# One transformer block with top-k routing, eight experts and an FP4 feed-forward: layer norms spread over four engines, Silu in place of Tanh in three units, new instruction orders

## What was changed

The centring of the norms ahead of the mixing and of the router (`n1B`, `n2B`) was a subtract-and-multiply on VectorE, one instruction for each tile. Now VectorE computes only `shift = -mean * rstd`, and ScalarE computes `rstd * x + shift` (`n1c`, `n2c`). In units 0 to 4 of the feed-forward the two VectorE operations for each tile are replaced by `shift` (`fS`) on VectorE, the scaling on ScalarE (`fn`), and a multiplication with 1 + cb and an addition of sb on GpSimd over all tiles of a unit (`fm`). In units 5, 6 and 7 ScalarE computes Silu itself, so that one of VectorE's two products for each tile falls away; units 0 to 4 keep Tanh. Code to put expert sums on two other engines is there but its list, `FAR_SUM`, is empty. `yo` lies in the memory of `n1T`. All four orders are new; the filler matmuls go from 66 to 32. Only the first and last lines of TensorE's order are shown.

```diff
+BY_SILU = (5, 6, 7)
+
+FAR_NORM = (0, 1, 2, 3, 4)
+
+FAR_SUM = ()
...
-modh.0.0-1 mod.0.0-1 spare.9.0 hT.0.0 spare.3.1 hr.0.0 wT.0.0 spare.1.2 srow.0.0 wM.0.0 scol.0.0 spare.16.3
-place.0.0 spare.2.4 hT.1.0 spare.3.5 hr.1.0 perm.0.0-1 srow.1.0 spare.4.6 scol.1.0 spare.1.7 n1.0.0 spare.3.8
...
-spare.10.12 h2T.7.0 dn.4.1 gu.7.0 hqT.5.0 hqT.6.0 spare.2.13 dn.5.0 spare.4.14 dn.6.0 hqT.7.0 spare.3.15 dn.7.0
+mod.0.0 modh.0.1 modh.0.0 mod.0.1 spare.7.0 hT.0.0 hr.0.0 wT.0.0 srow.0.0 wM.0.0 scol.0.0 spare.11.1 place.0.0
+hT.1.0 hr.1.0 perm.0.0-1 srow.1.0 scol.1.0 spare.2.2 n1.0.0 inproj.0.3 mix.0.0 inproj.0.0-2 hT.2.0-1 place.1.0
...
+h2T.6.0 down.4.6 dn.3.0 down.4.7 hqT.4.0-1 gu.6.0 dn.4.0 spare.9.3 h2T.7.0 dn.4.1 gu.7.0 hqT.5.0 hqT.6.0 dn.5.0
+spare.3.4 dn.6.0 hqT.7.0 dn.7.0
...
+                elif kind == "fm":
+                    _, half, first, tiles = UNITS[a]
+                    fs, span, k = ffa[:, a % 2, 0:tiles, :], slice(first, first + tiles), N_FM[(kind, a, i)]
+                    pool.wait_ge(fn_ready, N_FN[("fn", a, 0)])
+                    pool.wait_ge(mod_rows[1], 16)
+                    nc.gpsimd.tensor_tensor(fs, fs, mod_r[:, span, CB, :], ALU.mult).then_inc(fm_step, 1)
+                    pool.wait_ge(fm_step, k)
+                    nc.gpsimd.tensor_tensor(fs, fs, mod_r[:, span, SB, :], ALU.add).then_inc(fm_ready, 1)
...
+                elif kind in ("n1c", "n2c"):
+                    (b0, nb), n = GROUPS[a], LN[(kind[1], a)]
+                    k = N_XH[(kind, a, 0)] - 1
+                    if k >= 2:
+                        wait_aux_full(act, XH_STEPS[k - 2][0][0:2], XH_STEPS[k - 2][1], 0, 0)
+                    act.wait_ge(shift_ready, N_SHIFT[(kind[0:2] + "B", a, 0)])
+                    for t in range(nb):
+                        src = hp[:, b0 + t, 0, 0:D] if kind == "n1c" else acc[:, b0 + t, :]
+                        last = A.activation(xh[:, k % 2, t, :], src, ACT.Identity, scale=rstd[:, n, t:t + 1],
+                                            bias=shift[:, n, t:t + 1])
+                    last.then_inc(xh_ready, 1)
+                elif kind == "fn":
+                    _, half, first, tiles = UNITS[a]
+                    n = LN[("f", a)]
+                    act.wait_ge(shift_ready, N_SHIFT[("fS", a, 0)])
+                    for t in range(tiles):
+                        last = A.activation(ffa[:, a % 2, t, :], xp[:, first + t, half, :], ACT.Identity,
+                                            scale=rstd[:, n, t:t + 1], bias=shift[:, n, t:t + 1])
+                    last.then_inc(fn_ready, 1)
...
-                elif kind == "gtanh":
+                elif kind == "gact":
                     j = N_GTH[(kind, a, i)] - 1
                     wait_aux_full(act, "gu", a, i, 0)
                     if j >= 2:
                         _, u, k = list(N_GTH)[j - 2]
-                        wait_aux_taken(act, "gu", u, k, 0)
-                    A.activation(gth[:, j % 2, :], aux("gu", a, i, 0)[:, 0:I], ACT.Tanh, scale=0.5
-                                 ).then_inc(gth_ready, 1)
+                        wait_aux_taken(act, "gu", u, k, 1)
+                    if a in BY_SILU:
+                        A.activation(gth[:, j % 2, :], aux("gu", a, i, 0)[:, 0:I], ACT.Silu
+                                     ).then_inc(aux_taken("gu", a, i, 0), 1)
+                    else:
+                        A.activation(gth[:, j % 2, :], aux("gu", a, i, 0)[:, 0:I], ACT.Tanh, scale=0.5
+                                     ).then_inc(gth_ready, 1)
...
-            def centre(name, a, src, root):
-
-                n, k = LN[(name, a)], N_XH[("n" + name + "B", a, 0)] - 1
-                if k >= 2:
-                    before = XH_STEPS[k - 2]
-                    wait_aux_full(dve, before[0][0:2], before[1], 0, 0)
+            def shifted(name, a, w, root):
+                n = LN[(name, a)]
                 dve.wait_ge(rstd_ready, N_RSTD[root])
-                for t in range(GROUPS[a][1]):
-                    last = V.tensor_scalar(xh[:, k % 2, t, :], src(t), mv[:, n, t, 0:1], rstd[:, n, t:t + 1],
-                                           ALU.subtract, ALU.mult)
-                last.then_inc(xh_ready, 1)
+                V.scalar_tensor_tensor(shift[:, n, 0:w], mv[:, n, 0:w, 0], -1.0, rstd[:, n, 0:w], ALU.mult, ALU.mult
+                                       ).then_inc(shift_ready, 1)
...
+                elif kind == "fS":
+                    shifted("f", a, UNITS[a][3], ("rsf", a, 0))
...
-                    for t in range(tiles):
+                    for t in range(0 if a in FAR_NORM else tiles):
                         last = V.scalar_tensor_tensor(fs[:, t, :], xp[:, first + t, half, :], mv[:, n, t, 0:1],
                                                       mod_r[:, first + t, CB, :], ALU.subtract, ALU.mult)
-                    link(last)
+                    if a not in FAR_NORM:
+                        link(last)
                 elif kind == "fq":
                     g, half, first, tiles = UNITS[a]
                     n, fs = LN[("f", a)], ffa[:, a % 2, :, :]
-                    dve.wait_ge(rstd_ready, N_RSTD[("rsf", a, 0)])
-                    for t in range(tiles):
-                        last = V.scalar_tensor_tensor(fs[:, t, :], fs[:, t, :], rstd[:, n, t:t + 1],
-                                                      mod_r[:, first + t, SB, :], ALU.mult, ALU.add)
-                    link(last)
+                    if a in FAR_NORM:
+                        dve.wait_ge(fm_ready, N_FM[("fm", a, 0)])
+                    else:
+                        dve.wait_ge(rstd_ready, N_RSTD[("rsf", a, 0)])
+                        for t in range(tiles):
+                            last = V.scalar_tensor_tensor(fs[:, t, :], fs[:, t, :], rstd[:, n, t:t + 1],
+                                                          mod_r[:, first + t, SB, :], ALU.mult, ALU.add)
+                        link(last)
                     scaled((kind, a, i), fs[:, 0:tiles, :].rearrange("p t d -> p (t d)"), tiles * D // BLK, 1.0)
...
                 elif kind == "hh":
-                    j = N_GTH[("gtanh", a, i)] - 1
+                    j = N_GTH[("gact", a, i)] - 1
                     p, t = divmod(i, 2)
                     q = PAIRS[(a, p)]
+                    if q >= 2:
+                        dve.wait_ge(qa_ready, QUANT[HQS[q - 2]] + 1)
                     dst = hh[:, q % 2, t * I:(t + 1) * I]
-                    dve.wait_ge(gth_ready, j + 1)
-                    V.scalar_tensor_tensor(dst, gth[:, j % 2, :], 1.0, aux("gu", a, i, 0)[:, 0:I], ALU.add, ALU.mult
-                                           ).then_inc(aux_taken("gu", a, i, 0), 1)
+                    src = gth[:, j % 2, :]
+                    if a not in BY_SILU:
+                        dve.wait_ge(gth_ready, N_TANH_G[("gact", a, i)])
+                        V.scalar_tensor_tensor(dst, src, 1.0, aux("gu", a, i, 0)[:, 0:I], ALU.add, ALU.mult
+                                               ).then_inc(aux_taken("gu", a, i, 0), 1)
+                        src = dst
                     wait_aux_taken(dve, "gu", a, i, 0)
                     wait_aux_full(dve, "gu", a, i, 1)
-                    V.tensor_tensor(dst, dst, aux("gu", a, i, 1)[:, 0:I], ALU.mult).then_inc(aux_taken("gu", a, i, 1), 1)
+                    V.tensor_tensor(dst, src, aux("gu", a, i, 1)[:, 0:I], ALU.mult).then_inc(aux_taken("gu", a, i, 1), 1)
                     wait_aux_taken(dve, "gu", a, i, 1)
                 elif kind == "hq":
                     t = width_of(a)
-                    scaled((kind, a, i), hh[:, PAIRS[(a, i)] % 2, 0:t * I], t * I // BLK, 0.5)
+                    scaled((kind, a, i), hh[:, PAIRS[(a, i)] % 2, 0:t * I], t * I // BLK,
+                           1.0 if a in BY_SILU else 0.5)
```

More of the change, by code:

```diff
@@ new lines @@
+up.0.1 inproj.1.3 up.0.2 gateT.0.0 up.0.3 mix.1.0 down.0.0 bias2.0.0 up.0.4 down.0.1 up.0.5 attn.1.0 down.0.2-3
+up.0.6 place.2.0 up.0.7 down.0.4-5 n2.1.0 up.0.8 perm.2.0 soft.0.0 perm.2.1 down.0.6 up.0.9 down.0.7 up.0.10-11
+logits.1.0 down.0.8-9 n1.2.0 up.0.12-13 down.0.10-11 wqT.0.0 up.0.14 inproj.2.0 perm.2.2 up.0.15 up.1.0 down.0.12
+h2T.0.0 down.0.13 inproj.2.1 up.1.1 down.0.14-15 inproj.2.2 up.1.2 gateT.1.0 up.1.3 inproj.2.3 mix.2.0 bias2.1.0
+wqT.0.1 perm.2.3 soft.1.0 down.1.0-1 up.1.4-5 attn.2.0 gu.0.0 down.1.2 up.1.6 down.1.3 up.1.7 down.1.4 h2T.1.0
@@ new lines @@
+down.1.5 up.1.8-9 down.1.6-7 up.1.10 n2.2.0 gu.0.1 up.1.11 logits.2.0 gu.1.0 down.1.8-9 h2T.2.0 up.1.12 down.1.10
+up.1.13 down.1.11 up.1.14-15 gateT.2.0 down.1.12-13 up.2.0 wqT.0.2 down.1.14-15 up.2.1-2 gu.1.1 up.2.3 down.2.0
+bias2.2.0 down.2.1 gu.2.0 up.2.4 gu.2.1 up.2.5 down.2.2-3 up.2.6-7 down.2.4-5 up.2.8-9 down.2.6-7 up.2.10 h2T.3.0
+up.2.11 down.2.8 up.2.12 down.2.9 hqT.0.0 soft.2.0 up.2.13-14 down.2.10-11 gu.3.0 up.2.15 down.2.12-13 up.3.0
```

(97 more changed lines are left out.)

59 lines of the change are left out of this document (13 added, 46 removed).

## The computation

```python
mod = (silu(c) @ wmod).reshape(8, 6, 1, 128)            # sa, ca, ga, sb, cb, gb
ga, gb = [(2*(v >= 0) - 1) * max(abs(v), 0.25) for v in (ga, gb)]
h = layernorm(x) * (1 + ca) + sa
# the attention stand-in: choose 128 of 256 tokens by score, in each batch
scores = relu(h @ modr_w1 + b1) @ modr_w2 + b2          # top-k, softmax weights w, sorted indices
tok = h[chosen]
uv = ln1(tok) @ m_in_w                                  # u, res: 256 columns each
u = u * conv_w[:, 3] + conv_b
y = u * (B.sum(-1) * C) * silu(res)                     # B, C from u @ xproj_w
tok = tok + y @ m_out_w
n2 = ln2(tok)
gate = renormalised top 2 of softmax(n2 @ r_w + r_b)    # 8 experts
tok += sum_e gate[:, e] * (gelu(n2 @ w1[e] + b1[e]) @ w2[e] + b2[e])   # hidden 512, every expert on every token
x = x + ga * h.at[chosen].set(tok * w)
# the feed-forward with blockwise FP4 rounding (blocks of 16, scale = max / 6)
h = layernorm(x) * (1 + cb) + sb
x = x + gb * fp4_linear(silu(fp4_linear(h, w_gate)) * fp4_linear(h, w_up), w_down)   # inner 352
```

## The kernel as it stood

| | |
|---|---|
| median of three runs | 245.18 us (244.76 to 246.43) |
| span of the profiled execution | 243.2 us |
| TensorE busy | 216.8 us (89%) |
| VectorE busy | 198.6 us (82%) |
| ScalarE busy | 128.7 us (53%) |
| GpSimd busy | 80.7 us (33%) |
| granted TensorE clock, in shares of full speed | 1.00 everywhere but 70 to 80 us and 220 us to the end (0.83) |
| filler matmuls (`up_ps<-lower,ones_b`) | 16.4 us busy |
| variance operation L759, x2 and x4 columns | 169 and 248 ns |
| ScalarE table loads at L693 (Gelu) | 5, 1283 ns each |
| VectorE operation over 128x128 at L797 and at L798, two of each | 288 and 833 ns mean |
| VectorE's waits for `down_ps` before L1002 | 13.9 us in 11 waits |
| TensorE's waits for `acc` before L1085 | 5.0 us in 8 waits |

### Profiler output for the unedited kernel

The page is one execution under the profiler, slowest core; times in us unless marked ns, Lnnn a source line. Parts: engine busy times, 40 slices in busy tenths (PEclk is TensorE's granted clock), DMA queues, the critical chain, the costliest instruction groups (busy, mean ns, idle before and its releaser), DMA issues.

```text
span 243.2 us, 4483 instructions
## 1 busy us (share of the span) xinstructions
PE 216.8 (89%) x1416; PEld 176.8 (73%) x1421; DVE 198.6 (82%) x657; ACT 128.7 (53%) x340; POOL 80.7 (33%) x103
## 2 busy tenths in 40 slices
PE   2998998998979999988999999989999998996970
PEld 1354667798968769867887788978878987984740
DVE  4789998999998999993875979969978996789950
ACT  2253656976925954653754545643555656542320
POOL 7591127501562100470021121012422250653861
PEclk9999999999988999999999999999999999999796
DMA  6699682200010000010000000000000000000100
GB/s 157 175 323 368 220 312 68 58 0 0 13 34 3 0 0 0 12 35 1 3 0 0 0 3 1 0 3 0 3 22 1 0 26 0 13 32 1 35 32 22
DMA packets 9126, 12.01 MB, mean 49 GB/s; under 512 B 1184, under 2 KB 5256, under 8 KB 9104
## 3 DMA queue, kind: packets, MB, share of 16 engines
q1 hardware_dynamic: 8080, 9.63, 12.0%
q0 software_dynamic: 1024, 2.10, 3.0%
HBM read 10.65 MB, written 1.07 MB: 48 GB/s over the span
## 4 chain that ended last, share of the span: by engine, by line
DVE 47%; PE 35%; issue 9%; DMA 2%; ACT 2%; POOL 2%; SPq 0%; DVEq 0%; ACTq 0%
PE aux_ps L1085 12%; PE up_ps L1085 11%; PE down_ps L1085 10%; DVE acc L1002 6%; DVE qa L797 4%; DVE q_am L784 3%; DVE stats L754 3%; PE aux_ps L1088 3%; DVE qa L798 2%; DVE hh L1058 2%; DVE hh L1054 2%; DVE ffa L1034 2%; DVE q_ri L786 2%; DVE qa L788 2%; DVE q_sc L785 1%
## 5 line engine op out<-in xcount | busy, mean ns | idle before, releaser
L693 ACT ACTIVATE h1T<-up_ps,par 128x256 f32<-128x256 f32 (+1 forms) x160 | 57.3, 429 | 39.4 <-PE up_ps L1085 37.7
L1085 PE MATMUL down_ps<-w_s,h1T 128*128 128x128 f32 x512 | 65.8, 279 | 5.0 <-DVE acc L1002 5.0
L1085 PEld LDWEIGHTS down_ps<-w_s,h1T 128*128 128x128 f32 x512 | 62.1, 193 | 9.9 <-issue 8.9
L1085 PE MATMUL up_ps<-n2T,w_s 128*128 128x256 f32 (+1 forms) x320 | 66.0, 344 | 0.9 <-ACT h1T L693 0.9
L1085 PEld LDWEIGHTS up_ps<-n2T,w_s 128*128 128x128 f32 x320 | 50.5, 193 | 6.9 <-issue 2.2
L1002 DVE SCALAR_TENSOR_TENSOR acc<-down_ps,gate,acc 128x128 f32<-128x128 f32 x64 | 20.1, 346 | 14.3 <-PE down_ps L1085 13.9
L504 POOL TENSOR_TENSOR rstd<-veps,half_pow 128x2 f32<-128x2 f32 (+3 forms) x17 | 15.2, 896 | 44.1 <-DVE veps L759 43.9
L410 POOL TENSOR_TENSOR hq<-qa,q_sc 128x704 f32<-128x704 f32 x7 | 9.7, 1391 | 42.9 <-DVE qa L798 42.9
L578 ACT ACTIVATE qb<-qa 128x704 f32<-128x704 f32 (+5 forms) x20 | 11.5, 573 | 22.9 <-DVE qa L788 22.9
L1085 PE MATMUL aux_ps<-w_guT,h2T 128*128 128x352 f32 x64 | 22.8, 480 | 0.0
L521 POOL DMA_INDIRECT xp<-x_dram,row_ix x16 | 16.3, 1022 | 16.5 <-DVE row_ix L904 13.2
(11 more groups left out here) (189 smaller groups left out, 340.1 us busy)
## 6 DMA issues: line engine op xcount, KB each, us to landing
w_s<-moe_w_dram SPq DMA_DIRECT2D x16, 256.0 KB, 5.5
mod_r<-mod_dram SPq DMA_DIRECT2D x1, 2048.0 KB, 7.6
mod_r<-mod_dram SPq DMA_DIRECT2D x1, 768.0 KB, 4.4
hx<-x_dram SPq DMA_DIRECT2D x2, 256.0 KB, 4.0
hx<-x_dram SPq DMA_DIRECT2D x1, 512.0 KB, 6.3
wmod_s<-wmod_dram SPq DMA_DIRECT2D x1, 256.0 KB, 4.6
w_in_s<-w_in_dram SPq DMA_DIRECT2D x1, 256.0 KB, 5.5
w_gu_s<-w_gu_dram SPq DMA_DIRECT2D x2, 128.0 KB, 5.6
```

Source lines behind the costliest of these rows:

```text
L693: last = A.activation(h1T[:, m % 2, hc, 0:n], up_ps[j % UP_BANKS][:, h * n:(h + 1) * n], ACT.Gelu, bias=col("moe_b1", e * HC + hc))
L1085: return nc.tensor.matmul(o, lhsT=l, rhs=r, start=start, stop=stop)
```

## Forecast, written ahead of the run

It took VectorE and TensorE, both nearly full, as the bound: 9 to 10 us off VectorE at 47% give 4.5 us, less 1.5 us for handoffs, about 3 us less in total. Forecast 242.0 us, range 238 to 246.5.

## Timing with the edit

Faster: a run takes 1.3% less time than it did.

The changed kernel takes 242.06 us (241.1 to 243.15, four runs) against 244.97 us for the kernel before beside it (244.39 to 246.43, four runs): ratio 0.987, 95% interval 0.9833 to 0.9906. That is 1.3% or 3 us faster. The profiled execution of the changed kernel took 241.1 us, the least of the four, so the profiled spans differ by 4.0 us where the medians differ by 2.9.

The account below looks back on a forecast made before the run.

Parts of the forecast that it names:

- The bound: From about 10 to 220 us VectorE and TensorE nearly full; the chain of waits 47% on VectorE, 35% on TensorE.
- What comes off VectorE: Centrings and scalings of five units, front centrings, four gate products: 15.9 us off, 2.2 us of shifts in, net 13.7 us.
- What comes back, and by whom: Half of GpSimd's new 8 to 9 us holds VectorE up: 4 us given back, 9 to 10 us left.
- VectorE's time at 47% of its length, all parts alike: The 9 to 10 us left off VectorE, priced at its 47% share of the chain, give 4.5 us.
- The front: The longer norm route adds a handoff, about 0.5 us each time on the chain, some three times: 1.5 us against.
- The tail: Units 6 and 7 save one VectorE operation of 0.52 us each, already inside the sum.
- The way to end slower: Fewer fillers, Silu's table loads and GpSimd's hold on VectorE together give about 248 us; slower by over 1%: chance 0.16.
- three signs: Granted clock drops in the front; Silu forces 1.28 us table loads between Gelus; GpSimd holds VectorE for all its new work.

## Review

### Why the prediction was right in its total and not in its parts

The prediction said 242.0 us and the kernel takes 242.06; that close a match is luck, as the parts below show. The main cause of the gain is the one it named, with a condition that it did not see: work taken off VectorE closes the gaps in TensorE's expert stream, under orders that leave room for the longer route. Between the first and the last expert matmul (the middle below; the front lies ahead of it, the tail behind it) TensorE's idle time fell from 9.3 to 2.8 us and the stretch from 174.5 to 165.2 us. With the same new orders and all the moved work put back on VectorE the kernel took 248.27 us against 242.06, and that stretch was 173.0 us with 8.1 us idle. TensorE's waits in the kernel before, from 40 us to the end of the experts (engine, tile, line, releaser: total us, times, longest):

```profile
PE down_ps L1085 <- DVE acc L1002: 5.0, 8, 1.8
PE aux_ps L1088 <- DVE xh L770: 2.4, 2, 1.7
PE up_ps L1085 <- ACT h1T L693: 0.9, 2, 0.5
PE aux_ps L1088 <- DVE gate L988: 0.5, 1, 0.5
```

and in the changed kernel:

```profile
PE down_ps L1169 <- ACT h1T L762: 1.5, 1, 1.5
PE down_ps L1169 <- DVE acc L1071: 0.9, 2, 0.6
PE aux_ps L1169 <- ACT uT L736: 0.3, 1, 0.3
```

The waits for VectorE went from 7.9 to 0.9 us. Two parts carry the gain under the new orders, which by themselves cost 3.3 us: the norms of feed-forward units 0 to 4 off VectorE (2.2 us) and Silu in place of Tanh in the last three units (2.9 us). The second works also by what waits behind VectorE, and not by its load alone, as told below.

**The bound.** The prediction read two nearly full engines between which the chain passes. That holds: the chain went from 47% VectorE and 35% TensorE to 31% and 44%.

**What comes off VectorE.** It counted 15.9 us off, 2.2 us of shifts on, 4 us given back, so 9 to 10 us. Measured by busy time: 198.6 to 190.7, 7.9 us. The eleven shifts take 1.9 us. The 15.9 us are counts times mean durations; instructions that follow each other overlap a little (16 of 0.347 us make 5.6 us, and their busy time is 4.9), and by busy time the same rows are 14.0 us, so 12.1 net of the shifts, of which 4.2 came back.

**What comes back, and by whom.** The size was about right, the source was not. It let half of GpSimd's new 8 to 9 us (measured 8.7) hold VectorE up. But the kernel with the new orders and none of the new GpSimd work already had VectorE busy 200.5 us, 1.9 us more than the kernel before. And in the trace only two VectorE operations beside the new work are clearly stretched. Timeline of the changed kernel, first a VectorE operation that is not stretched, then the longer of the two stretches:

```profile
76.27 0.73 POOL L579 TENSOR_TENSOR ffa<-ffa,mod_r 128x256 f32<-128x256 f32 x1
76.48 0.61 DVE L1071 SCALAR_TENSOR_TENSOR acc<-down_ps,gate,acc 128x128 f32<-128x128 f32 x2 [2.01 <-PE down_ps L1169]
...
95.47 0.73 POOL L577 TENSOR_TENSOR ffa<-ffa,mod_r 128x256 f32<-128x256 f32 x1
...
96.02 1.86 DVE L1010 TENSOR_TENSOR yT<-yT,uT 128x512 f32<-128x512 f32 x2
96.28 1.05 POOL L579 TENSOR_TENSOR ffa<-ffa,mod_r 128x256 f32<-128x256 f32 x1
```

The same pair took 1.3 us before, at 688 ns each, so some 0.5 us were lost. The other large stretches stand beside GpSimd's old work; here GpSimd scales a 128x704 tile back, and a 128x128 operation takes 1.94 us where its twin takes 0.29:

```profile
217.20 1.94 DVE L864 SCALAR_TENSOR_TENSOR qa<-qb,qa 128x128 f32<-128x128 f32 x1
217.59 1.39 POOL L436 TENSOR_TENSOR hq<-qa,q_sc 128x704 f32<-128x704 f32 x1
219.17 0.29 DVE L865 SCALAR_TENSOR_TENSOR qa<-qb,qa 128x128 f32<-128x128 f32 x1
```

The expert sum at 76.48 us, which reads PSUM and one tensor in SBUF, took its usual 0.61 us for two in the middle of a GpSimd multiplication. The Trainium skill's page "SBUF — State Buffer", section "SBUF: two separate sides", says that VectorE and GpSimd exclude each other when VectorE's operation has two SBUF inputs and GpSimd's reads SBUF; the pair at 96.02 us and the sum at 76.48 us agree with it. In the third case the stretch covers the GpSimd product, but VectorE's record begins 0.39 us ahead of it, so what held VectorE at its start stays open.

**VectorE's time at 47% of its length, all parts alike.** The prediction priced every microsecond off VectorE alike, at its share of the chain. This step failed. With the norms of units 0 to 4 alone back on VectorE the kernel took 244.2 us: by ratios they are worth 2.2 us, for 5.6 us of VectorE's busy time. With the centring ahead of mixing and router alone back it took 240.94 us: 3.2 us of VectorE's busy time had moved away for no gain that shows (-0.4 us, give or take 1.5). With Tanh instead of Silu it took 245.2 us: 2.9 us, though the four products are 2.1 us of VectorE's time and its busy time in all differed by only 0.4 us, as other operations were stretched less. Silu on ScalarE gives a PSUM bank back without VectorE; with Tanh TensorE waited 1.9 us at once for VectorE to give it back. By ratios the parts sum to 4.7 us (2.2 + 2.9 - 0.4), and all undone together cost 6.5 us; that difference is within the intervals, so whether the parts add up stays open. The share of an engine in the chain is an average and prices no single piece.

**The front.** The prediction charged 1.5 us for longer handoffs. The new placement under the old orders, with all 66 fillers, delayed the first expert matmul by 1.6 us, so that price is right for those orders, as they were put in by hand. But the changed kernel's front is 4.7 us longer, and with the old placement under the new orders it is as late (44.38 us). The new order of VectorE puts the quantisation of the gate weights ahead of the first `attn`; VectorE's timeline of the changed kernel:

```profile
35.75 0.54 DVE L851 TENSOR_REDUCE q_am<-w_gu_s 128x24 f32<-128x384 f32 x1
...
36.88 0.56 DVE L855 SCALAR_TENSOR_TENSOR qa<-w_gu_s,q_ri 128x384 f32<-128x384 f32 x1
...
37.35 0.61 DVE L1023 SCALAR_TENSOR_TENSOR acc<-aux_ps,small,hp 128x128 f32<-128x128 f32 x2
```

and of the kernel before:

```profile
34.74 0.61 DVE L956 SCALAR_TENSOR_TENSOR acc<-aux_ps,small,hp 128x128 f32<-128x128 f32 x2
...
40.64 0.55 DVE L784 TENSOR_REDUCE q_am<-w_gu_s 128x24 f32<-128x384 f32 x1
```

That is 1.6 of the 2.6 us by which this step is later. TensorE's order also puts two projections ahead of the first `up`. These two points are read from the traces and were not undone one by one. What was undone: with 48 fillers in the front instead of 20 the first expert matmul came 1.0 us earlier, and with the front centring back on VectorE 0.3 us. The rest of the 4.7 us stays open.

**The tail.** It was to become shorter by two operations of 0.52 us. It became 0.7 us longer (28.7 to 29.4). So the saving did not show. With Tanh in all units it was 30.6 us, but TensorE waited as long there, and the 1.2 us more are its busy time at a clock of 0.76 instead of 0.81; with the new orders and all the moved work back, Tanh too, it was 29.6 us at 0.81. So that Silu saves time in the tail is not shown, and what made the tail longer stays open. Its fillers were also cut, from 19 to 12, and TensorE's longest wait there, for the tile `h2q` from VectorE, is 3.2 us instead of 2.1; ahead of it stands the stretched operation of 1.94 us shown above.

**The way to end slower.** The prediction named three signs, and two came: the clock fell to 0.57 to 0.58 on average in three stretches of the front, and ScalarE loads tables 13 times instead of 10, five of them for the switches between Silu and Gelu (6.4 us on ScalarE). The third, that GpSimd would hold VectorE for all of its new work, did not come. The two together did not bring the 248 us named for them, and the sum of the prediction had no term for the clock. With the fillers back in the front the clock stayed at 1.00 there and the kernel took 239.72 us, 1.6 us by ratios and 2.3 us by medians below the changed kernel, though the intervals just touch; with Tanh, so without the five loads, it was slower and not faster. The loads fell on slack: they lie between 189 and 214 us, and TensorE waited for nothing from 185 to 215 us. The page "ScalarE: Activation LUTs" of the Trainium skill, section "What ACT_TABLE_LOAD costs", gives about 1283 ns for a load, whatever the set; the trace agrees, with 1283 ns.

So the total was right because errors cancelled. In the profiled executions the middle gained 9.3 us where some 4.5 had been forecast, and the front and tail lost 5.4 where 1.5 had been.

### What to carry to other kernels

Placement and order are one change: here each alone made the kernel slower (248.27 us for the orders, 253.84 us for the placement put into the old orders by hand, against 244.97), and together they made it 3 us faster. Price a moved operation by what waits behind it, here a PSUM bank, and not by its engine's share of the chain. If filler matmuls are thinned, look at the granted clock in the stretch just ahead of real work.

### What was not expected of the hardware

- Thinning the fillers ahead of the first `up` from 47 to 20 brought the clock down. It was 1.00 in the kernel before, and in the changed kernel 0.50 (1.2 GHz) from 18 to 20 and from 44 to 46 us, and 0.58, 0.57 and 0.58 on average over 16 to 20, 30 to 34 and 44 to 48 us. Ahead of each fall TensorE had stood idle for part of the time: it was busy 5.0 of 6 us from 10 to 16, 6.4 of 10 us from 20 to 30 and 7.3 of 10 us from 34 to 44 us. With 48 fillers it was busy 5.7, 8.8 and 7.9 us there, and the clock was 1.00 in all three. The mean clock of a run was 0.941 to 0.956 with 20 fillers and 0.968 to 0.985 with 48, four runs each. Where the falls lie differs between executions: the kernel with the front centring back, with the same 20 fillers, had 1.00 from 16 to 20 and from 44 to 48 us and 0.50 from 30 to 34 us. In the kernel with Tanh everywhere and 20 fillers the mean clock of a run lay between 0.935 (246.8 and 246.2 us) and 0.972 (244.2 and 243.9 us), with the two shortest runs (243.3 and 243.5 us) at 0.961 and 0.965, so part of the scatter of such a kernel goes with this clock.
- A ScalarE activation over 128x128 from SBUF with scale and bias as columns took 483 to 486 ns; the weight copy of the kernel before, from PSUM with one such column, took 362 ns. Which of the two differences costs the rest was not tried. The 10 us forecast for ScalarE's new activations became 12.0 us.
- Silu does not share a table with Gelu here (a load of 1283 ns at each switch), while Tanh and Gelu alternate before and after without any.
